# Key and value tiles of L2 and L3 split into heads and tails, a broadcast bias and a half Fourier product

**Profiler page.** One profiled execution on the slowest core, in us unless ns is written; L12 is line 12 of the kernel. 1 busy time (PEld: TensorE's weight loads), 2 busy tenths in 40 slices (PEclk: granted clock), 3 DMA queues, 4 the chain that ended last, 5 costly groups with the idle time before them and its releaser, 6 DMA issues.

```text
span 277.5 us, 3589 instructions; the slowest of 8 cores (274.6 to 277.5 us)
## 1 busy us (share of the span) xinstructions
PE 257.0 (93%) x1213; PEld 186.6 (67%) x1213; DVE 201.4 (73%) x361; ACT 155.4 (56%) x349; POOL 150.2 (54%) x112
## 2 busy tenths in 40 slices
PE   2888999999799999999999997899999999999894
PEld 0567889776354476778888874555767888887651
DVE  0454698865767587788998889545779988888644
ACT  1435888341431332788888896032088888886410
POOL 0007198901020081899999499900058999949200
PEclk9999999999999999999999999979999999999999
DMA  6979999998944569996787664536986674000001
GB/s 172 307 254 327 312 326 348 334 326 280 283 158 167 175 244 276 314 346 200 265 295 260 240 255 155 200 105 194 276 295 247 213 283 161 2 0 0 2 0 38
DMA packets 11092, 59.89 MB, mean 216 GB/s; under 512 B 1633, under 2 KB 2913, under 8 KB 4802
## 3 DMA queue, kind: packets, MB, share of 16 engines
q1 hardware_dynamic: 11026, 59.53, 64.4%
q0 software_dynamic: 48, 0.13, 0.2%
HBM read 59.40 MB, written 0.26 MB: 215 GB/s over the span
## 4 chain that ended last, share of the span: by engine, by line
PE 64%; POOL 11%; DVE 10%; DMA 8%; ACT 3%; SPq 1%; issue 1%; DVEq 0%
POOL tails L1233 9%; DMA raw<-in_L_Q 8%; PE ps L414 7%; PE ps L552 5%; PE ps L470 5%; PE ps L527 4%; PE ps L522 4%; DVE tails L743 4%; PE ps L523 4%; PE ps L317 4%; PE ps L315 4%; PE ps L316 4%; PE ps L454 3%; PE ps L485 3%; PE ps L561 2%; POOL rows L1251 1%
## 5 line engine op out<-in xcount | busy, mean ns | idle before, releaser
L1233 POOL TENSOR_TENSOR tails<-raw,heads 128x512 fp32r<-128x512 f32 (+2 forms) x72 | 108.4, 1536 | 28.7 <-ACT heads L1062 28.5
L1062 ACT CAST heads<-raw 128x1024 fp32r<-128x1024 f32 (+2 forms) x80 | 80.2, 1034 | 11.7 <-DMA raw<-in_L_Q 11.6
L743 DVE TENSOR_TENSOR tails<-raw,heads 128x1024 fp32r<-128x1024 f32 (+2 forms) x44 | 67.0, 1529 | 3.3 <-ACT heads L1062 3.3
L1101 ACT ACTIVATE ps<-ps,negmax 128x128 f32<-128x128 f32 (+1 forms) x80 | 28.9, 361 | 28.6 <-DVE negmax L827 28.3
L414 PE MATMUL ps<-raw,ct 128*128 128x512 f32 (+1 forms) x80 | 38.2, 599 | 6.0 <-DMA raw<-in_L_K 6.0
L1251 POOL TENSOR_TENSOR rows<-rows,swapped 128x512 f32<-128x512 f32 x16 | 29.8, 1862 | 25.7 <-DVE swapped L801 25.7
L522 PE MATMUL ps<-heads,ot_hi 128*128 128x512 f32 (+1 forms) x80 | 34.5, 431 | 0.9 <-POOL tails L1233 0.5
L1239 POOL TENSOR_TENSOR rstd<-ve,minus_half 128x1 f32<-128x1 f32 x8 | 4.6, 576 | 50.0 <-DVE ve L753 40.9
L523 PE MATMUL ps<-tails,ot_hi 128*128 128x512 f32 (+1 forms) x80 | 31.4, 393 | 0.0
L850 DVE TENSOR_TENSOR pt_lo<-ps,pt_hi 128x512 fp32r<-128x512 f32 (+1 forms) x28 | 16.7, 613 | 16.6 <-ACT pt_hi L1115 16.4
L414 PEld LDWEIGHTS ps<-raw,ct 128*128 128x128 f32 x80 | 14.5, 199 | 17.8 <-issue 8.7
(11 more groups left out here) (145 smaller groups left out, 443.7 us busy)
## 6 DMA issues: line engine op xcount, KB each, us to landing
raw<-in_L_O SPq DMA_DIRECT2D x20, 1024.0 KB, 6.7
raw<-in_L_Q SPq DMA_DIRECT2D x16, 1024.0 KB, 6.3
raw<-in_L_K SPq DMA_DIRECT2D x4, 1024.0 KB, 15.8
raw<-in_L_F SPq DMA_DIRECT2D x4, 1024.0 KB, 12.5
raw<-in_L_V SPq DMA_DIRECT2D x4, 1024.0 KB, 7.4
raw<-in_L_Q SPq DMA_DIRECT2D x4, 768.0 KB, 14.7
raw<-in_L_G SPq DMA_DIRECT2D x1, 1024.0 KB, 18.9
raw<-in_L_V SPq DMA_DIRECT2D x1, 768.0 KB, 12.0
```

The costliest lines, as they stand in the source:

```text
L743: v.tensor_tensor(tails[0:parts, k, cols], raw[0:parts, k, cols], heads[0:parts, s % HEADS, cols], ALU.subtract).then_inc(w_tail_v, 1)
L1062: act.copy(heads[0:parts, s % HEADS, cols], raw[0:parts, k % RING, cols]).then_inc(w_head, 1)
L1233: gp.tensor_tensor(tails[0:parts, k, piece], raw[0:parts, k, piece], heads[0:parts, s % HEADS, piece], ALU.subtract).then_inc(w_tail_p, 1)
```

**Timings so far.**

- time, median of 3 runs: 279.81 us (279.13 to 293.57)
- profiled execution, its own time: 279.27 us
- its span on the slowest core: 277.5 us
- PE / DVE / ACT / POOL busy: 257.0 / 201.4 / 155.4 / 150.2 us
- moved by DMA: 59.89 MB, mean 216 GB/s
- line 414, plain fp32 products of ctx, with 512 columns and 384: x80 records, 38.2 us
- line 1233, tails on POOL: x72, 108.4 us, mean 1536 ns
- line 743, tails on DVE: x44, 67.0 us, mean 1529 ns
- line 1062, heads on ACT: x80, 80.2 us, mean 1034 ns

**Computes.**

```python
x = x + tanh(g_xattn[0]) * L0_xattn(ln(x), ctx, Wq, Wk, Wv, Wo)   # 16 heads of 96, keys from ctx and x
x = x + tanh(g_ffn[0])   * L0_ffn(ln(x))                          # base product + top-2 of 8 LoRA experts
x = x + tanh(g_xattn[1]) * L1_xattn(ln(x), ctx, ctx)              # linear attention, no weights
x = x + tanh(g_ffn[1])   * L1_ffn(ln(x))                          # x @ W.T + b + 0.5 * irfft-like transform
x = x + tanh(g_xattn[2]) * L2_xattn(ln(x), ctx, ctx, pos, mask)   # 32 heads of 128, rotary; K, V = ctx @ Wk, ctx @ Wv
x = x + tanh(g_ffn[2])   * L2_ffn(ln(x))                          # base + bias + top-2 experts
x = x + tanh(g_xattn[3]) * L3_xattn(ln(x), ctx, ctx)              # as L2, causal
x = x + tanh(g_ffn[3])   * L3_ffn(ln(x))                          # base + bias + thresholded experts
# L1_ffn: decoded = (x @ enc.T) @ (coefs * mask), summed over 3 experts, 512 real Fourier
# coefficients per row, then the inverse real transform of length 512
```

**Modification.** Four tiles, L2 K 0, L2 K 1, L2 V 0 and L3 K 0, are split like the query tiles, with the context split once at the start into `ct_hi` (ScalarE) and `ct_lo` (VectorE). Their tails go to GpSimd, and the tail of L0 O 3 goes from GpSimd to VectorE. The bias is loaded already broadcast to 128 partitions, behind tile 16, and VectorE adds it from SBUF; the three products with ones are gone. The Fourier rows are ordered into even and odd ones, so that only the first 256 columns are multiplied, and VectorE puts the two halves together. ScalarE, GpSimd and SyncE have some items in another order.

```diff
+SPLIT_KV = [("L2", "K", 0), ("L2", "K", 1), ("L2", "V", 0), ("L3", "K", 0)]
+SPLIT = [tile for tile in TILES if tile[1] in "QO" or tile in SPLIT_KV]
@@ tail_on_vector
-        return tile not in (("L0", "O", 3), ("L2", "O", 7), ("L3", "O", 6))
+        return tile not in (("L2", "O", 7), ("L3", "O", 6))
+    if kind in "KV":
+        return False
@@ tails_in_step
-    end = {"L0": SPLIT_AT["L2", "Q", 0], ...
+    end = {"L0": SPLIT_AT["L3", "K", 0], ...
@@ sync
             tiles(3, 4)
+            tiles(4, 6)
             sp.dma_start(gates[:], ...)
             sp.dma_start(bthr[:], ...)
             sp.dma_start(pos_i[:], inp["pos"]).then_inc(pos_in, 16)
-            tiles(4, 6)
...
-            sp.dma_start(bias[:]..., inp["bias"]).then_inc(bias_in, 16)
-            tiles(11, 26)
+            tiles(11, 17)
+            sp.dma_start(bias[:]..., inp["bias"].broadcast_to([P, 3 * D])).then_inc(bias_in, 16)
+            tiles(17, 26)
@@ tensor, project: the Fourier tile
-                        mm = pe.matmul(ps[0:L1_RANK, bank, :], ws[:, c], raw[:, k % RING, c * D:(c + 1) * D],
-                                       start=c == 0, stop=c == C - 1)
+                        odd = c // 2
+                        mm = pe.matmul(ps[0:L1_RANK, bank, odd * D // 2:(odd + 1) * D // 2], ws[:, c],
+                                       raw[:, k % RING, c * D // 2:(c + 1) * D // 2], start=c % 2 == 0, stop=c % 2 == 1)
@@ tensor, project: a split key or value tile
+                if tile in SPLIT_KV:
+                    w_hi, w_lo = parts_of(tile)
+                    if tile == SPLIT_KV[0] and chunks[0] == 0:
+                        pe.wait_ge(ct_tail, 1)
+                    for c in chunks:
+                        if c % 2 == 0:
+                            wait_half(tile, c // 2)
+                        mm = triple(pe, dst, ct_hi[:, c], ct_lo[:, c], w_hi[:, c * cols:(c + 1) * cols],
+                                    w_lo[:, c * cols:(c + 1) * cols], c == 0, c == C - 1)
@@ tensor
-            base_bias(1)      # and base_bias(2), base_bias(3)
@@ vector
+            def fourier_halves():
+                v.wait_ge(gk_halved, 1)
+                odd = ps[0:L1_RANK, bank_of(ITEM["L1", "G", 0]), D // 2:D]
+                v.scalar_tensor_tensor(out=gk[:, 0:D // 2], in0=odd, scalar=0.5, in1=gk_even[:], op0=ALU.mult, op1=ALU.add)
+                v.scalar_tensor_tensor(out=gk[:, D // 2:D], in0=odd, scalar=-0.5, in1=gk_even[:], ...).then_inc(gk_done, 1)
...
+            v.tensor_tensor(ct_lo[:], ct[:], ct_hi[:], ALU.subtract).then_inc(ct_tail, 1)
@@ scalar
+            act.copy(ct_hi[:], ct[:]).then_inc(ct_head, 1)
...
             steps(L0, 1)
-            split_heads(2)
             norm_head("F0")
             gate_exps(0)
-            split_heads(1)
+            split_heads(2)
             weighed_out(0)
...
             value(("L2", "V", 0))
-            split_heads(1)
+            split_heads(3)
@@ gpsimd, last step of L0
                         masks()
+                    split_tails(mine)
+                    if L is L0 and g == L.groups - 1:
                         add_rotated(("L2", "K", 0))
-                    split_tails(mine)
...
             norm_rstd("A0")
+            split_tails(2)
             positions()
-            split_tails(2)
...
             norm_rstd("A1")
+            split_tails(2)
             norm_rstd("F1")
```

More of the change, by code:

```diff
@@ L81 @@
 TILE_AT = {tile: n for n, tile in enumerate(TILES)}
-SPLIT = [tile for tile in TILES if tile[1] in "QO"]
+SPLIT_KV = [("L2", "K", 0), ("L2", "K", 1), ("L2", "V", 0), ("L3", "K", 0)]
+SPLIT = [tile for tile in TILES if tile[1] in "QO" or tile in SPLIT_KV]
 SPLIT_AT = {tile: n for n, tile in enumerate(SPLIT)}
@@ L92, in tile_shape @@
         return 96, TILE
+    if kind == "G":
+        return P, TILE // 2
     return P, TILE
@@ L111, in tails_in_step @@
     start = SPLIT_AT[L.name, "O", 0] + 1 + 2 * g
-    end = {"L0": SPLIT_AT["L2", "Q", 0], "L2": SPLIT_AT["L3", "Q", 2] + 1, "L3": len(SPLIT)}[L.name]
+    end = {"L0": SPLIT_AT["L3", "K", 0], "L2": SPLIT_AT["L3", "Q", 2] + 1, "L3": len(SPLIT)}[L.name]
     return SPLIT[start:min(start + 2, end)]
@@ L140, in build @@
         ct = new("ct", [P, C, P])
+        ct_hi, ct_lo = new("ct_hi", [P, C, P], F32R), new("ct_lo", [P, C, P], F32R)
         ctx_rows, key_exp, key_turned = new("ctx_rows", [P, D]), new("key_exp", [P, D]), new("key_turned", [P, C, P])
@@ L165, in build @@
         ident_r = new("ident_r", [P, P], F32R)
-        ones = new("ones", [P, P])
         gates, tg = new("gates", [P, 8]), new("tg", [P, 8])
@@ L179, in build @@
         enc, gk, et = new("enc", [P, C, L1_RANK]), new("gk", [L1_RANK, D]), new("et", [L1_RANK, P])
-        bias = new("bias", [1, 3, D])
+        gk_even = new("gk_even", [L1_RANK, D // 2])
+        bias = new("bias", [P, 3, D])
         FF = []
@@ L208, in build @@
         projected = sem("projected")
+        ct_head, ct_tail = sem("ct_head"), sem("ct_tail")
         plain_rows = sem("plain_rows")
@@ L211, in build @@
         vals_head, vals_done, gk_done = sem("vals_head"), sem("vals_done"), sem("gk_done")
+        gk_halved = sem("gk_halved")
         row_t, cols_done = sem("row_t"), sem("cols_done")
@@ L216, in build @@
         ws_done = sem("ws_done")
-        f_bias, f_gates, f_base, f_nmax, f_exp, f_weighed, f_t, f_cols, f_y = (sem("f_bias"), sem("f_gates"), sem("f_base"), sem("f_nmax"), sem("f_exp"),
+        f_gates, f_base, f_nmax, f_exp, f_weighed, f_t, f_cols, f_y = (sem("f_gates"), sem("f_base"), sem("f_nmax"), sem("f_exp"),
                                                                        sem("f_weighed"), sem("f_t"), sem("f_cols"), sem("f_y"))
@@ L283, in bank_of @@
             return S_BANK if ITEMS[n] == ("L0", "Q", 0) else first_banks[ITEMS[n][1]]
-        def bias_bank(f):
-            return Y_BANK if f == 2 else PROJ_BANK
         def bank_left(n):
@@ L354, in _ @@
                     sp.dma_start(enc[:].rearrange("p c n -> p (c n)"), inp["F1_enc"]).then_inc(small_in[1], 16)
-            sp.dma_start(bias[:].rearrange("p f d -> p (f d)"), inp["bias"]).then_inc(bias_in, 16)
             sp.dma_start(mask_in[:], inp["mask"]).then_inc(mask_loaded, 16)
@@ L358, in _ @@
             sp.dma_start(rope["L3"][:].rearrange("p s d -> p (s d)"), inp["rope3"]).then_inc(rope3_in, 16)
-            tiles(11, 26)
+            tiles(11, 17)
+            sp.dma_start(bias[:].rearrange("p f d -> p (f d)"), inp["bias"].broadcast_to([P, 3 * D])).then_inc(bias_in, 16)
+            tiles(17, 26)
             for f in (2, 3):
@@ L401, in project @@
                 dst = ps[:, bank, 0:cols]
+                if tile in SPLIT_KV:
[7 more added lines that the diff above has]
+                                    w_lo[:, c * cols:(c + 1) * cols], c == 0, c == C - 1)
+                    if chunks[-1] == C - 1:
+                        mm.then_inc(projected, 1)
+                    return
                 if kind != "Q":
@@ L537, in norm_turn @@
                         mm.then_inc(ln_t, 1)
[L539 to L543, removed]
             def base(f):
@@ L706, in _ @@
             norm_turn("F2")
-            base_bias(2)
             gate_products(2)
@@ L714, in _ @@
             steps(L3)
-            base_bias(3)
             norm_turn("F3")
@@ L863, in feed_bias @@
             def feed_bias(f):
-                v.wait_ge(f_bias, f)
-                noted(v.scalar_tensor_tensor(out=x[:], in0=ps[:, bias_bank(f), :], scalar=tg[:, 2 * f + 1:2 * f + 2], in1=x[:],
+                if f == 1:
+                    v.wait_ge(bias_in, 16)
+                noted(v.scalar_tensor_tensor(out=x[:], in0=bias[:, f - 1], scalar=tg[:, 2 * f + 1:2 * f + 2], in1=x[:],
                                              op0=ALU.mult, op1=ALU.add))
+            def fourier_halves():
+                v.wait_ge(gk_halved, 1)
+                odd = ps[0:L1_RANK, bank_of(ITEM["L1", "G", 0]), D // 2:D]
+                v.scalar_tensor_tensor(out=gk[:, 0:D // 2], in0=odd, scalar=0.5, in1=gk_even[:], op0=ALU.mult, op1=ALU.add)
+                v.scalar_tensor_tensor(out=gk[:, D // 2:D], in0=odd, scalar=-0.5, in1=gk_even[:], op0=ALU.mult,
+                                       op1=ALU.add).then_inc(gk_done, 1)
             def feed_residual(f, last=False):
@@ L947, in steps @@
                 split_tails(owed)
-            v.memset(minus_half[:], -0.5)
-            v.memset(ones[:], 1.0).then_inc(filled, 1)
+            v.memset(minus_half[:], -0.5).then_inc(filled, 1)
             v.wait_ge(x_in, 16)
@@ L953, in _ @@
             norm_rows("A0")
+            v.wait_ge(ct_head, 1)
+            v.tensor_tensor(ct_lo[:], ct[:], ct_hi[:], ALU.subtract).then_inc(ct_tail, 1)
             norm_tail("A0")
             split_tails(2)
+            columns(("L0", "K", 0))
             v.wait_ge(rows_in, 16)
             v.tensor_reduce(k_negmax[:], ctx_rows[:], X_AXIS, ALU.max, negate=True).then_inc(key_max, 1)
```

(28 more changed lines are left out.)

**After the run.** Change in run time: +0.74%.

The change makes the kernel slower: the ratio to the kernel before is 1.0074, with a 95% interval of 1.0044 to 1.0104, about 2.1 us, or 0.7 per cent. Forecast were 277.0 us, 2.8 us faster.

A forecast was written before the change was run, and what follows sets the result against it. TensorE, busy 257.0 of 277.5 us, was taken to bound nearly every stage up to the last residual. Gains of 3.4 us less 0.6 made 2.8 us faster: 277.0 us, with 273.5 to 280.0 eight times in ten.

The forecast's parts named there:

- The step that failed: At L1's Fourier product: attended rows ready at 84.24, first Fourier part ending at 84.92, so 0.6 of 0.9 us gained.
- The strongest way to the other side: GpSimd's late key row and norm hold the feed-forward 3 us more, L3 K 0's tails hold the next norm: 281 us.
- The key row itself: First feed-forward: eight more GpSimd pieces ahead of the rotated key row, about 70.9 instead of 66.7 us; TensorE waits.
- filler against the latency behind it: In TensorE's stages: removed work, 8.6 us at most, counts only where no other wait ends just behind it.
- the third bias product: At the kernel's end: it lies under the last residual, so removing it gains nothing.
- both Fourier parts and the first bias: At L1: 0.6 us for the first Fourier part, 0.4 for the second, plus one of two biases together worth 0.9.
- second bias: Bias product counted with the first: 0.9 us gained for the two, with copies of the turned rows behind them.
- split V 0 tile: At L2 V 0: plain tile ends at 80.95, residual, norm and exponential at 80.87, so nothing gained.
- split L3 K 0 tile: At the L3 K 0 key tile: splitting it gains 0.8 us.
- split L2 K 0 and K 1: At the two L2 key tiles: splitting them gains 0.7 us together.
- GpSimd beside VectorE: Beside VectorE's work: GpSimd's new 25 us less 6 for L0 O 3 slow it, 0.6 us taken off the gain.

**Why the prediction was wrong.**

**The main cause.** The kernel got slower because VectorE's program writes two halves of the L2 Q 0 tail ahead of the attended rows of L1, and their heads come late. On core 6 these two operations run until 84.48 us; on every core TensorE waits 3.0 us for the attended rows, and behind that wait its granted clock falls to 0.50. With nothing changed but these two tails, moved behind the two operations in which VectorE puts the Fourier halves together, the kernel took 273.0 us (median span of its cores) instead of 276.2 us of the kernel before on the same chip, 3.2 us faster; with the tails ahead, as the change has them, it is 2.1 us slower. Nearly all of this swing of 5.3 us stands in one stage. From the first product with the key exponentials of L1 to the turn of L2's first norm TensorE took 15.2 us before, 17.2 to 20.1 us in the changed kernel (18.5 us in the mean of its six cores with a mean clock over 0.96) and 13.5 us with the tails moved. Of the 5.0 us between the last two, 2.8 us are the wait. The rest goes with the clock: from the turned attended rows to the Fourier product the changed kernel took 8.68 us on its best core and 11.60 us on its worst, and with the tails moved, at full clock, 7.83 us, so 0.9 to 3.8 us.

**The step that failed** is the sentence that a half of the first Fourier part's 0.9 us is gained because the attended rows "are ready at 84.24". It took VectorE's ready time from the trace of before, though the change moves work in that very program: two tails instead of one stand ahead of the reciprocal, and ScalarE casts their heads only behind the V 0 values. When each half can start was not asked. In place of a gain of 0.6 us the runs show a wait of 3.0 us. The strongest way to the other side that was named was GpSimd's late key row at the first feed-forward, with a kernel of 281 us. The time came near that number, but not by that way: on core 6 the wait for the key row was 0.47 us, and from the turn of the feed-forward's norm (F0) to the gate products the changed kernel took 1.46 us in the mean of eight cores against 1.81 us before. The key row itself was late, as forecast, but less: it ended at 69.35 us on core 6, where about 70.9 us were forecast.

**No term for the clock.** The forecast had none. A wait of 3.0 us was followed by 0.50 on every core, a wait of 1.87 us, with GpSimd's tails moved away, on six of eight, and waits of 1.05 us (the kernel before with the late heads and tails alone) and 0.80 us (the changed kernel with one tail ahead) on none. The Trainium skill, "TensorE: Matmul & The Clock Gate", Part 1, describes two states of the clock gate, 1.2 GHz for an idle engine and 2.4 GHz for a busy one. The trace agrees: on core 6 the stretches ahead of the wait are at 1.00, the one behind it at 0.50, and from 90 us on it is 1.00 again.

**What was right, and what was luck.** The way of counting, filler against the latency behind it, holds in the stage of L1, and the third bias product, which was put at nothing, gave nothing: from the last products with the output weights' heads (`ot_lo`) to the turn of the last norm it is 2.45 us before and after. Forecast were 3.4 us of gain less 0.6 us for VectorE beside GpSimd; with the two tails moved, 3.2 us reached the end. The terms, read on core 6 before and with the tails moved:

| term | forecast | stretch of TensorE | before | tails moved |
|---|---|---|---|---|
| both Fourier parts and the first bias | 1.45 us | first product with the key exponentials to encoder product | 7.69 us | 6.33 us |
| second bias | 0.45 us | turn of L2's feed-forward norm (F2) to turn of L3's first norm (A3) | 9.37 us | 8.68 us |
| split V 0 tile | nothing | last expert product to first product with the key exponentials | 5.03 us | 4.73 us |
| split L3 K 0 tile | 0.8 us | Fourier product to the last turned rows ahead of L2's first scores | 11.32 us | 11.33 us |
| split L2 K 0 and K 1 | 0.7 us | first norm's turn to the turn of L0's feed-forward norm | 58.1 to 59.7 us, all cores | 58.4 to 59.9 us, full-clock cores |

The forecast for the biases was 0.9 us for two; a half of it is put in each row. The split L3 K 0 tile gave nothing, since TensorE now waits 0.37 us there for VectorE's copy of the key rows. The two L2 key tiles cannot be read, as the cores differ by more than their term.

The terms that can be read make 2.3 us, and the clock makes part of the rest: in the profiled execution of the kernel before it fell at the last feed-forward on four of eight cores (12.1 to 12.2 us from there to the end instead of 10.5) and at L2's feed-forward on two more, with the tails moved at neither on its four full-clock cores. That 3.2 lies so near to the forecast 2.8 is in part luck.

**GpSimd beside VectorE** was put at 0.6 us, spread out. It is in places: two tails of 1024 elements took 3.50 us beside GpSimd's tails and 2.36 us without them, which is 1.1 us of the 3.0 us wait, and the rows of the norm at the first feed-forward took 1.07 us on core 6 and 2.31 us on core 3, instead of 0.49. The Trainium skill, "SBUF — State Buffer", section "Who interferes with whom", says that VectorE and GpSimd share one pair of ports, that a VectorE operation with two SBUF inputs contends there with GpSimd's reads, and that one in a mode that uses both ports, which a tensor by scalar operation can enter, blocks GpSimd or is blocked by it for a whole instruction. The trace agrees in kind: on core 3 the tensor by scalar operation took 1.82 us more than alone, with a piece of a tail and then the key row (1.25 us) under way on GpSimd.

**What to carry to other kernels.**

When a change moves work within an engine's fixed program, redo the ready times of that program in every stage that it touches; that the totals agree says nothing on the stage where a critical small operation now stands behind two large ones. Put the small operation that TensorE waits for ahead of bulk work whose deadline is far off, and ask of bulk work when its input is there. Look at the granted clock behind every new wait of TensorE, on every core: here it cost 0.9 to 3.8 us beside a wait of 3.0 us.

**What the runs showed that was not expected.**

- The clock does not go by the length of a wait alone. In the same place of nearly the same program it fell behind 3.0 us on every core, behind 1.87 us on six of eight, and not behind 0.80 or 1.05 us. In the attention of L2 TensorE waits 1.6 us for the probabilities in the kernel before and in the changed one; before, none of eight cores lost clock there, and with the change five of six undisturbed cores did (84.3 to 84.5 us for this stage instead of 83.4, and 83.8 us on the sixth). What decides this was not tried.
- On cores 1, 3 and 7 of the changed kernel the clock stayed at 0.50 two to three times as long as on core 6, for the same wait: the stage took 10.51 to 11.60 us there instead of 8.90.
- A tensor by scalar operation of 128 x 512 on VectorE took 0.49, 1.07 or 2.31 us, by what GpSimd had under way.
- One late tail ahead of the attended rows (a wait of 0.80 us) cost 0.6 us in its stage and nothing in the span that could be seen; two (3.01 us) cost 3.7 to 6.6 us in the same stage.
